# Query, key and value products split into three fp32r products, with deeper ternary buffering and softplus moved to GpSimd

## The edit

The attention weights are split into an fp32r high half (ScalarE copies) and the rest (GpSimd subtractions) while the lookups run. Layernorm 3 is split like layernorms 2 and 4, and each query, key and value product becomes three fp32r products. The ternary loads get four buffers and a semaphore each. Softplus is worked out on GpSimd, but for the reciprocal. The lists of all four engines are put in another order.

```diff
+        qkw_hi = sb("qkw_hi", [P, KT, 2 * D], F32R)
+        qkw_lo = sb("qkw_lo", [P, KT, 2 * D], F32R)
+        vw_hi = sb("vw_hi", [P, KT, D], F32R)
+        vw_lo = sb("vw_lo", [P, KT, D], F32R)
...
-        q_b = [sb(f"q_b{i}", [P, QC], BF16) for i in range(2)]
+        QB = 4
+        q_b = [sb(f"q_b{i}", [P, QC], BF16) for i in range(QB)]
...
             def load_ternary(q):
-                if q < 2:
-                    pool.wait_ge(idx_in[IR - 1], 16)
+                if q < QB:
+                    pool.wait_ge(idx_in[IR - 1 if q < 2 else NL - 1], 16)
                 else:
-                    pool.wait_ge(q_add, q - 1)
+                    pool.wait_ge(q_add, q - QB + 1)
...
+            def weights_low(n):                       # GpSimd
+                pool.wait_ge(w_hi, n + 1)
+                if n == 0:
+                    g.tensor_tensor(qkw_lo[:], qkw[:], f32(qkw_hi[:]), ALU.subtract).then_inc(w_lo, 1)
+                else:
+                    g.tensor_tensor(vw_lo[:], vow[:, 0, :, :], f32(vw_hi[:]), ALU.subtract).then_inc(w_lo, 1)
...
-            first_step()                              # GpSimd's list
             spread_rows()
             identity()
+            first_step()
             head_mask()
+            gate_bias()
             gate_blocks()
+            softplus_first()                          # 6 instructions
+            softplus_last()                           # 5 instructions, after VectorE's reciprocal
             ln_pow(1, 0)
             ln_shift(1, 0)
             load_ternary(0)
             load_ternary(1)
             ln_pow(1, 1)
             ln_shift(1, 1)
+            weights_low(0)
+            weights_low(1)
             ln_pow(2, 0)
             ln_shift(2, 0)
+            load_ternary(3)
             load_ternary(2)
+            load_ternary(4)
             ln_pow(2, 1)
-            load_ternary(3)
+            load_ternary(5)
             ln_pow(3, 0)
             ln_shift(3, 0)
-            load_ternary(4)
-            load_ternary(5)
...
+            def weights_high(n):                      # ScalarE
+                act.wait_ge(att_in, 16 * 4)
+                if n == 0:
+                    s.activation(qkw_hi[:], qkw[:], ACT.Copy).then_inc(w_hi, 1)
+                else:
+                    s.activation(vw_hi[:], vow[:, 0, :, :], ACT.Copy).then_inc(w_hi, 1)
...
             def ln_low(k, b):                         # VectorE, now for layernorm 3 too
                 dve.wait_ge(ln_n[k], b + 1)
+                if k == 3:
+                    dve.wait_ge(f_z[b], NF)
...
-            ternary_clamp(4)                          # VectorE's list, behind layernorm 3 of sequence 1
-            ternary_cut(4)
-            ternary_sign(4)
+            ternary_clamp(5)
+            ternary_cut(5)
+            ln_low(3, 1)
+            ternary_sign(5)
             add_to_x(3, 0)
...
-                products([(bank[QK_BANK[t]][:], [(n_f[:, f, tok], qkw[:, f, :]) for f in range(KT)])], True, True).then_inc(qk_z, 1)
+                pe.wait_ge(w_lo, 1)
+                pe.wait_ge(ln_lo[3], b + 1)
+                products([(bank[QK_BANK[t]][:], [(h[:, f, tok], w[:, f, :]) for f in range(KT)
+                                                 for h, w in ((n_hi, qkw_hi), (n_hi, qkw_lo), (n_lo, qkw_hi))])], True, True).then_inc(qk_z, 1)
...
-                products([(z[:, m, :], [(vow[:, 0, f, m * P:(m + 1) * P], n_f[:, f, seq(b)]) for f in range(KT)])
+                products([(z[:, m, :], [(w[:, f, m * P:(m + 1) * P], h[:, f, seq(b)]) for f in range(KT)
+                                        for w, h in ((vw_hi, n_hi), (vw_lo, n_hi), (vw_hi, n_lo))])
```

More of the change, by code:

```diff
@@ L203, in per_seq @@
             return [sem(f"{name}_{b}") for b in range(SQ)]
-        x_in, q_in = per_seq("x_in"), [sem(f"q_in{i}") for i in range(2)]
+        x_in, q_in = per_seq("x_in"), [sem(f"q_in{i}") for i in range(QN)]
         idx_in = [sem(f"idx_in{i}") for i in range(NL)]
@@ L208, in build @@
         con0, con1, con, ent_ok, ent_in, grp0, grp, qtr, blk = sems("con0 con1 con ent_ok ent_in grp0 grp qtr blk")
-        gm, gd, sp_a, sp_d, tab, bh = sems("gm gd sp_a sp_d tab bh")
+        gm, gd, sp_a, sp_d, sp_e, tab, bh = sems("gm gd sp_a sp_d sp_e tab bh")
         ln_st, ln_mv, ln_ve, ln_rs, ln_nr = [per_norm(n) for n in ("ln_st", "ln_mv", "ln_ve", "ln_rs", "ln_nr")]
         ln_xe, ln_xo, ln_t, ln_n = [per_norm(n) for n in ("ln_xe", "ln_xo", "ln_t", "ln_n")]
-        ln_lo = [None, None, sem("ln_lo_2"), None, sem("ln_lo_4")]
+        ln_lo = [None, None] + [sem(f"ln_lo_{k}") for k in range(2, 5)]
         g_z, g_t = [[sem(f"{n}_{i}") for i in "xa"] for n in ("g_z", "g_t")]
@@ L355, in head_mask, with gate_bias, softplus_first, softplus_last @@
                 g.memset(quarter[:], 0.25).then_inc(qtr, 1)
+            def gate_bias():
+                pool.wait_ge(gate_in, 16)
+                g.tensor_scalar(bias_h[:], bias_g, 0.5, None, ALU.mult).then_inc(bh, 1)
+            def softplus_first():
+                pool.wait_ge(sp_a, 3)
+                g.tensor_scalar(sp[:, 3, :], sp[:, 2, :], 1.0, None, ALU.add).then_inc(sp_d, 1)
+                pool.wait_ge(sp_d, 1)
+                g.tensor_scalar(sp[:, 5, :], sp[:, 3, :], 1.0, 1e-30, ALU.subtract, ALU.max).then_inc(sp_d, 1)
+                g.tensor_scalar(sp[:, 7, :], sp[:, 3, :], 1.0, None, ALU.is_equal).then_inc(sp_e, 1)
+                g.tensor_scalar(sp[:, 0, :], decay_p, 0.0, None, ALU.max).then_inc(sp_e, 1)
+                pool.wait_ge(sp_e, 1)
+                g.tensor_tensor(sp[:, 7, :], sp[:, 7, :], sp[:, 2, :], ALU.mult).then_inc(sp_e, 1)
+                g.tensor_tensor(sp[:, 4, :], sp[:, 4, :], sp[:, 2, :], ALU.mult).then_inc(sp_e, 1)
+            def softplus_last():
+                pool.wait_ge(sp_d, 3)
+                pool.wait_ge(sp_e, 4)
+                g.tensor_tensor(sp[:, 6, :], sp[:, 6, :], sp[:, 4, :], ALU.mult).then_inc(sp_d, 1)
+                pool.wait_ge(sp_d, 4)
+                g.tensor_tensor(sp[:, 6, :], sp[:, 6, :], sp[:, 7, :], ALU.add).then_inc(sp_d, 1)
+                pool.wait_ge(sp_d, 5)
+                g.tensor_tensor(sp[:, 6, :], sp[:, 6, :], sp[:, 0, :], ALU.add).then_inc(sp_d, 1)
+                pool.wait_ge(sp_d, 6)
+                g.tensor_scalar(decay_2[:], sp[:, 6, :], -8.0, None, ALU.mult).then_inc(sp_d, 1)
+                g.tensor_scalar(decay_1[:], sp[:, 6, :], -4.0, None, ALU.mult).then_inc(sp_d, 1)
             def gate_blocks():
@@ L557, in _ @@
             ln_copy(1, 0)
+            lookup_high(1)
+            gate_tanh(1, 0, 0)
+            gate_tanh(1, 1, 0)
+            decay(0, 0)
+            decay(1, 0)
+            weights_high(0)
+            lookup_high(2)
+            weights_high(1)
             gate_tanh(0, 0, 0)
-            gate_tanh(1, 0, 0)
-            lookup_high(1)
-            gate_tanh(1, 1, 0)
+            gate_tanh(0, 1, 0)
+            ln_norm_odd(1, 1)
+            lookup_high(3)
             decay_square(0, 0)
             decay_square(1, 0)
[L564 to L567, removed]
+            ln_copy(1, 1)
             multiplier(0)
-            lookup_high(3)
             ternary_abs(0)
[L571 to L574, removed]
             lookup_high(4)
             gate_tanh(0, 0, 1)
+            lookup_high(5)
+            ternary_mean(0, 0)
+            ternary_abs(1)
+            ternary_mean(0, 1)
             gate_tanh(0, 1, 1)
-            ternary_abs(1)
             gate_tanh(1, 0, 1)
+            gate_tanh(1, 1, 1)
+            ternary_mean(1, 0)
+            decay(0, 1)
+            decay_square(0, 1)
             ln_norm_odd(2, 0)
[L581 to L585, removed]
             decay_square(1, 1)
-            decay(0, 1)
             decay(1, 1)
             ternary_mean(1, 1)
+            ln_copy(2, 0)
             lookup_down(0)
@@ L615, in _ @@
             ternary_out(2)
+            ternary_abs(4)
             qk_even(0)
+            ternary_mean(4, 0)
             f_silu(4, 1)
+            ternary_mean(4, 1)
             ternary_out(3)
+            ternary_abs(5)
             f_silu(5, 1)
@@ L727, in table_spread, with softplus_reciprocal @@
                                 lut_part[k][:][:, :, None].to_broadcast([P, GROUPS, QUAD]), ALU.mult).then_inc(tab, 1)
[L729 to L754, removed]
+            def softplus_reciprocal():
+                dve.wait_ge(sp_d, 2)
+                v.reciprocal(sp[:, 6, :], sp[:, 5, :]).then_inc(sp_d, 1)
             def add_to_x(k, b):
@@ L933, in _ @@
             ln_stats(1, 1)
-            softplus(0)
             ln_mean(1, 0)
+            masks(0, 2)
             ln_mean(1, 1)
-            softplus(1)
-            masks(0, 2)
             masks(0, 3)
-            softplus(2)
             ln_var(1, 0)
+            softplus_reciprocal()
             masks(1, 0)
             masks(1, 1)
-            ln_norm_even(1, 0)
-            softplus(3)
             masks(1, 2)
             lookup_low(0)
```

(113 more changed lines are left out.)

200 lines of the change are left out of this document (92 added, 108 removed).

## What the kernel has to compute

```python
x = x + gated_recurrence(layernorm(x))     # sigmoid gates from 16 blocks of 16x16, decay = exp(-8 gate softplus(a_param)), scan over tokens
x = x + lut_ffn(layernorm(x))              # weights lut[idx], 256 -> 688 (gate, up) -> 256, silu(gate) * up
x = x + attention(layernorm(x))            # below
x = x + ternary_ffn(layernorm(x))          # 256 -> 2 x 1024 -> 256, rms_norm; weights quantized per group of 64

q, k, v = x @ Wq, x @ Wk, x @ Wv           # x: [2, 256, 256] per core
scores = q.T @ k / sqrt(8)                 # over the tokens: features by features
out = (softmax(scores) @ v.T).T @ Wo
w = w.astype(bf16); scale = max(mean(|w| per 64), 1e-8)
w_hat = clip(round(w / scale), -1, 1) * scale;  w = w + (w_hat - w)   # each step rounded to bf16
```

## The kernel as it stood

| what | value |
|---|---|
| device time, median of 3 runs | 133.74 us (132.56 to 133.88) |
| the profiled execution: its own time, and its span | 133.41 us, 131.9 us (core 4, the slowest) |
| spans of the 8 cores | 129.2 to 131.9 us |
| busy: TensorE, VectorE, ScalarE, GpSimd | 120.4 us (91%), 102.9 us (78%), 75.3 us (57%), 28.4 us (22%) |
| chain that ended last, by engine | TensorE 59%, VectorE 15%, issue 12%, DMA 4%, ScalarE 3%, GpSimd 2% |
| TensorE idle behind a named releaser, in all | 7.5 us; longest 1.9 us, before the first product of layernorm 4 (from VectorE's `n_lo`) |
| VectorE busy in 10 to 40 us | 29.85 us of 30 |
| softplus on VectorE | ten instructions of 0.14 to 0.17 us, from 9.4 to 19.7 us |
| granted TensorE clock, 95 to 100 us | 0.73; 0.96 or more in every other stretch |

### Profiler output for the unedited kernel

The page is one execution under the profiler, slowest core; times in us unless marked ns, Lnnn a source line. Parts: engine busy times, 40 slices in busy tenths (PEclk is TensorE's granted clock), DMA queues, the critical chain, the costliest instruction groups (busy, mean ns, idle before and its releaser), DMA issues.

```text
span 131.9 us, 3523 instructions; the slowest of 8 cores (129.2 to 131.9 us)
## 1 busy us (share of the span) xinstructions
PE 120.4 (91%) x990; PEld 87.3 (66%) x990; DVE 102.9 (78%) x256; ACT 75.3 (57%) x148; POOL 28.4 (22%) x55
## 2 busy tenths in 40 slices
PE   4996997989899999999999999899689998999990
PEld 1332453435348499679875877556488997999990
DVE  4479999999999999977698928589971799465662
ACT  0401389986999514275954295816375776467810
POOL 4803330301300003012002020102000268024560
PEclk9999999999999999999999999999977999999999
DMA  3798999925000000506002360000000000000013
GB/s 34 169 305 272 290 247 147 287 107 159 7 0 5 0 0 2 85 0 79 1 5 28 51 73 9 2 0 0 5 0 0 0 0 5 0 0 5 5 34 125
DMA packets 5298, 8.39 MB, mean 64 GB/s; under 512 B 544, under 2 KB 3616, under 8 KB 5280
## 3 DMA queue, kind: packets, MB, share of 16 engines
q1 hardware_dynamic: 3648, 6.59, 17.8%
q0 software_dynamic: 1632, 1.57, 9.1%
HBM read 9.21 MB, written 0.52 MB: 74 GB/s over the span
## 4 chain that ended last, share of the span: by engine, by line
PE 59%; DVE 15%; issue 12%; DMA 4%; ACT 3%; POOL 2%; DVEq 2%; SPq 0%; ACTq 0%; POOLq 0%
PE bank L1167 43%; PE bank L1206 10%; DMA idx<-gu_idx 4%; DVE mask L809 3%; PE bank L1185 3%; POOL ln_rs L368 2%; PE bank L1257 1%; PE bank L1331 1%; DVE fw_lo L814 1%; ACT L523 1%; PE bank L1224 1%; DVE xn L787 1%; DVE ln_mv L776 1%; DVE xn L795 1%; DVE g_tx L834 1%
## 5 line engine op out<-in xcount | busy, mean ns | idle before, releaser
L1206 PE MATMUL bank<-mask,table 128*32 128x512 bf16 (+1 forms) x432 | 24.9, 369 | 2.4 <-DVE mask L809 1.5
L809 DVE TENSOR_SCALAR mask<-idx,entry 128x2048 bf16<-128x2048 int16 (+1 forms) x36 | 24.3, 717 | 2.6 <-DMA idx<-gu_idx 2.6
L1206 PEld LDWEIGHTS bank<-mask,table 128*32 128x32 bf16 x432 | 10.2, 96 | 15.1 <-issue 8.5
L1167 PE MATMUL bank<-n_hi,tw 128*128 128x256 f32 x64 | 17.2, 304 | 1.9 <-DVE n_lo L800 1.9
L1167 PE MATMUL bank<-n_lo,tw 128*128 128x256 f32 x64 | 16.4, 290 | 0.0
L368 POOL TENSOR_TENSOR ln_rs<-ln_ve,minus_half 128x2 f32<-128x2 f32 x8 | 7.0, 874 | 35.5 <-DVE ln_ve L780 35.4
L1167 PEld LDWEIGHTS bank<-n_hi,tw 128*128 128x128 f32 x64 | 12.5, 196 | 2.8 <-issue 2.5
L379 POOL TENSOR_TENSOR t_acc<-t_acc,t_sq 128x256 f32<-128x256 f32 x12 | 9.3, 775 | 23.4 <-ACT t_sq L550 22.8
L1167 PE MATMUL bank<-n_hi,fw_hi 128*128 128x256 f32 x44 | 14.1, 320 | 0.0
L1167 PEld LDWEIGHTS bank<-n_lo,tw 128*128 128x128 f32 x64 | 12.7, 198 | 0.1
L1167 PE MATMUL bank<-n_hi,fw_lo 128*128 128x256 f32 x44 | 12.4, 282 | 0.0
(11 more groups left out here) (125 smaller groups left out, 262.1 us busy)
## 6 DMA issues: line engine op xcount, KB each, us to landing
idx<-gu_idx SPq DMA_DIRECT2D x4, 512.0 KB, 9.3
idx<-dn_idx SPq DMA_DIRECT2D x3, 512.0 KB, 4.3
q_b<-w_gu POOLq DMA_DIRECT2D x4, 256.0 KB, 6.6
idx<-gr_idx SPq DMA_DIRECT2D x2, 384.0 KB, 5.5
xr<-L_attn_x SPq DMA_DIRECT2D x2, 256.0 KB, 8.3
q_b<-w_pr POOLq DMA_DIRECT2D x2, 256.0 KB, 4.5
out<-xr SPq DMA_DIRECT2D x4, 128.0 KB, 1.7
qkw<-L_attn_Wq SPq DMA_DIRECT2D x1, 256.0 KB, 4.7
```

The costliest lines, as they stand in the source:

```text
L809: v.tensor_scalar(mask[n % MR][:, :, 0:w], idx[l % IR][:, 0:4 * w].rearrange("p (j w) -> p j w", w=w), entry[:, e:e + 1], None, ALU.is_equ ...
L1167: ins = mm(place, l, r, start=first and ins is None, stop=last and i == len(terms) - 1, skip_group_check=True)
L1206: last = mm(lookup_bank(l)[j * QUAD:(j + 1) * QUAD, :], table[:, e, k, :], mask[n % MR][:, j, 0:w], start=(e, k) == (0, 0), stop=(e, k) == ...
```

## A guess before measuring

TensorE was taken to bound the kernel from 40 us on, with VectorE full from 10 to 40 us. The terms -1.5 + 0.5 - 0.8 - 0.8 = -2.6 us gave 131.1 us, range 128.6 to 134.0 us.

## Timing with the edit

The kernel now needs 4.1% more time.

The changed kernel takes 138.94 us (median of 4 runs, 138.45 to 139.26) against 133.73 us before: 1.041 times as long, 95% interval 1.034 to 1.047. The forecast was 131.1 us.

The account below looks back on a forecast made before the run.

Parts of the forecast that it names:

- An fp32r matmul of 512 columns at twice the distance of one of 256: Query-key products on TensorE: 24 fp32r matmuls of 512 columns take 5.8 us, against 6.8 us for the float32 products.
- The products: 1.5 us less, nearly all on the path: Query, key and value products on TensorE: 8.7 us in place of 10.2 us, nearly all of the gain on the path.
- one unbroken chain of products: Attention stretch from 84 to 94 us: TensorE's products were said to run there as one unbroken chain.
- 0.69 us of VectorE for the low half of layernorm 3, 0.5 us counted: Between ScalarE's copy and the first product: 0.69 us of VectorE per sequence added, 0.5 us counted as loss.
- Nine softplus instructions less on VectorE give 0.8 us: VectorE's full stretch: nine instructions of about 0.15 us less, 1.3 us, of which 0.8 us counted as gain at TensorE.
- The earlier ternary tile saves 0.8 us ahead of layernorm 4: One tile's chain leaves VectorE's list before layernorm 4, where TensorE waits 1.9 us: 0.8 us counted as gain.
- The order of the lists: Reordered lists of the engines: the forecast's sum had no term for them.
- The rival: GpSimd's weight subtractions, about 4.7 us, delay layernorm 2's power by 3 us or more: about 135 us; slower by over 1%: 0.12.

## Afterwards

### Why the prediction was wrong

The main cause of the slowdown is the work given to GpSimd in the stretch where VectorE feeds TensorE, above all the subtractions that make the low halves of the weights: while they ran, VectorE's masks waited (3.67 us for two that take 1.15 us alone). With float32 products and no weight halves, all else changed, the kernel took 135.98 us in place of 138.94; with softplus back on VectorE too, 134.89; the kernel before takes 133.7. By the ratios to the kernel before (1.041, 1.020, 1.008), about 2.8 us (give or take 1.2) are the split of the weights and products, 1.5 us (0.9) the softplus on GpSimd, and 1.1 us (0.4) the new order and its buffers. In the old order the same parts cost more: the split alone 4.9 us, the softplus alone 3.2, all parts together 7.6. That the new order holds the loss to 5.2 us is its use; alone it is a small loss.

Step by step:

- **"An fp32r matmul of 512 columns at twice the distance of one of 256": right.** They follow each other after 0.23 us, and 24 of them take 5.6 us against the 6.8 us of the float32 products; forecast were 5.8. With the value products (2.9 us against 3.5) the products are 1.8 us shorter.
- **"The products: 1.5 us less, nearly all on the path": wrong.** From the first query-key product to the first product of the ternary feed-forward it took 28.3 us against 28.2 us before. In this stretch TensorE's busy time fell from 25.8 to 25.2 us and its waits grew by as much: it now waits for the low half, for the scaling of layernorm 3 and for the softmax's scaling (0.3 to 0.5 us each), and still 1.9 us for the low half of layernorm 4. In the new order, with and without the split, the stretch takes 28.3 and 28.7 us, and the one from the first feed-forward product to its start 27.2 and 26.7 us: what the products gained was lost ahead of them. The attention stretch was called "one unbroken chain of products" from its middle; its two ends hung on VectorE.
- **"0.69 us of VectorE for the low half of layernorm 3, 0.5 us counted": fair.** The first query-key product waited 0.37 us for it and that of sequence 1 0.32 us.
- **"Nine softplus instructions less on VectorE give 0.8 us": wrong in sign.** The last five of GpSimd's eleven softplus instructions wait for the reciprocal that stays on VectorE, and the power of layernorm 1 stands behind them: they ran from 11.27 to 13.77 us, and the power started at 13.85 us, not 11.81. With the softplus alone moved the kernel took 136.91 us: VectorE idled 2.09 us behind that power on the slowest core, and about as long on every other. The forecast took the instructions off the engine that was full and didn't price where they stood in the list of the one that was not. In the new order VectorE's wait there is 1.04 us, since more of its work stands ahead of the scaling that needs the power. With the power put ahead of those five instructions this wait was gone and the scaling came 1.1 us sooner, but the kernel took 139.60 us, no less than with them first: on three of the eight cores the next power of layernorm 1 then came late behind GpSimd's ternary loads.
- **"The earlier ternary tile saves 0.8 us ahead of layernorm 4": wrong.** The wait there is 1.9 us as before, and on the slowest core the low clock only moved, from 0.73 in 95 to 100 us to 0.83 in 100 to 110 us.
- **The order of the lists: put at nothing.** The sum had no term for it. The new order with its four buffers, without split and softplus, took 134.89 us, 1.1 us more than the kernel before: the scan comes 2.7 us later in it, with more masks ahead of it in VectorE's list.
- **The rival (GpSimd's subtractions delay the power of layernorm 2, about 135 us): right in place, wrong in kind.** It named the subtractions (4.7 us forecast, 2.74 + 1.58 measured) and a late power of layernorm 2 (38.88 us against 32.60, of which the new order alone makes 2.8). But it saw the danger as GpSimd coming late. It came in time: GpSimd was idle 11.3 us before that power. The subtractions held back VectorE: two masks took 3.67 us in place of 1.15, and TensorE waited. Counted from a core's first layernorm statistics, the recurrence's scan starts after 18.6 us in the kernel before and after 24.3 us in the changed one. Of these 5.7 us the new order makes 2.7 (21.3 us with the order and buffers alone), the softplus on GpSimd 0.5 (21.7 us without the split), and the subtractions 2.5 us: with them behind the masks it is 21.7 us again.

The failed step, besides the sign of the softplus, is a term that the sum did not have: making the weight halves was put at nothing there, and in the rival at GpSimd's time alone, though GpSimd's subtraction of two SBUF tensors holds up some of VectorE's instructions until it ends. With it the split as a whole cost about 2.8 us where 1.0 us of gain had been counted (1.5 at the products less 0.5 for the low half).

This mechanism showed at every place where the subtractions were tried. Beside them a mask took 2.12 us (0.61 alone), a product of two SBUF tensors 2.78 (0.69), a scaling of 256 columns 2.39 (0.41), an instruction of two columns 1.22 (0.17); an instruction with one operand in PSUM took its usual 0.68. The Trainium skill, SBUF — State Buffer, "SBUF: two separate sides", states it as a lock: VectorE instructions in a mode that uses two ports, or with two SBUF inputs against a GpSimd instruction that reads SBUF, and GpSimd's own instructions hold one pair of ports for a whole instruction, and the other side is fully blocked. The traces agree: a scaling that started 0.20 us after the subtraction ended 0.14 us after it.

Moving the subtractions behind the masks gave back about 1 us (137.76 us), as they then met an instruction that layernorm 3 waits for. Moving ScalarE's copies too, and the subtractions to where the scalings of layernorm 2 of sequence 1 run, made 142.52 us.

The waits are then made dearer by TensorE's clock. In the changed kernel TensorE was busy 1.26 us of the 4 us from 34 to 38 us, around the late scan, and its granted clock from 38 to 41 us was 0.50, the level of 1.2 GHz; in the kernel before it was busy 3.63 us of the same 4 and the clock stayed at 1.00. After the stretch of 20 to 30 us in which the kernel with the split alone left TensorE idle for 3.9 us, the granted clock of the next 10 us was 0.66. After the wait of 3.51 us, with copies and subtractions both moved later, it was 0.50 for more than 8 us. The Trainium skill, TensorE: Matmul & The Clock Gate, "What's actually happening", says that this gate has just two levels, 2.4 and 1.2 GHz, and that idleness brings the lower; the rows of 0.50 and 1.00 agree.

The dip is on every core. From 25 to 50 us the granted clock is 1.00 on all eight cores of the kernel before; on those of the changed kernel it is so much lower that 1.7 to 3.5 us of full clock are missing. Without the split 0 to 3.5 us are missing, with the new order alone 0 or 1.7 us. TensorE isn't busy all of that time, so this is an upper bound, an estimate from the granted clocks. It also says that the shares above hold their part of the clock: a later scan costs its wait and what the clock makes of it, and no run takes the two apart. Without the split, the core with a mean clock of 1.000 took 130.8 us and the one at 0.957 took 135.2.

What stays open: ScalarE's copies of the weights (1.7 us) were never moved or taken out by themselves. But with the subtractions behind the masks and the copies still early, the scan started 21.7 us after the first statistics, as it did in the kernel without copies and subtractions, and the first feed-forward product came 0.5 us later than there (34.8 and 34.3 us after the statistics, the median of the eight cores): up to there the copies cost 0.5 us or less. Not tried were a split whose subtractions run on VectorE itself, and the four buffers without the order.

### What to carry to other kernels

An engine that is mostly idle is not free: before moving work to GpSimd, ask which VectorE instructions will run beside it and whether they are of the kinds that were held up here, and what stands behind the moved work in GpSimd's own list. Five tiny instructions ahead of one power made a full engine wait 2.1 us, in a kernel that took 3.2 us longer. Work saved on the busiest engine counts only up to the waits at the ends of the stretch; look at those before the sum is made. When two traces are compared, take off the start of each core first: here it differs by about 2 us, as much as the effects. And a wait of 2 to 4 us of TensorE should be priced with the half clock that may follow it.

### What the runs showed of the hardware

- GpSimd's subtraction of 128x1024 float32 (2.35 to 2.75 us) held up VectorE's masks, scalings and a product of two SBUF tensors until it ended, and the one of 128x512 (1.29 to 1.71 us) even an instruction of two columns (1.22 us). Instructions with a PSUM operand (0.68 us) and the statistics of a layernorm (0.75 us for two) passed.
- It works the other way too. GpSimd's instructions on 128x2 took 0.50 to 0.53 us, once 1.15 us, between masks that run one after another and 0.19 to 0.23 us without, and the issue of one DMA from GpSimd took 3.66 us beside the masks on one core and 0.77 us where no mask ran. Beside the same masks another core issued both of its loads in 1.53 us, so it does not come every time.
- TensorE's granted clock fell to 0.50 without one long wait: from 34 to 38 us of the changed kernel TensorE waited 0.92, 1.10 and 1.05 us, with short products between.
- An fp32r product of 512 columns follows another after 0.23 us, one of 256 columns after 0.12 us; a float32 product of 512 columns is two instructions and costs 0.86 us (1.71 us for two products), so the three fp32r products that replace it are 0.17 us shorter.
